# Row maxima read over two neighbouring PSUM banks at once, and two banks for the exponentials

## The edit

The eight banks are declared as four pairs. A max unit now covers two heads: TensorE fills both banks of a pair (0 and 1, or 2 and 3), and VectorE reduces both in one instruction with two outputs per partition. There are 320 units instead of 640, on two pairs. The exponentials rotate over banks 4 and 7. The constants that pace the woven steps are changed so that, per head, the steps come about as often as before.

```diff
-TOPK_FROM, TOPK_EVERY = 20, 3
+TOPK_FROM, TOPK_PER_UNIT = 10, 2 / 3
+AHEAD = 6
+PAIRS = G // 2
-MAX_BANKS = (0, 1, 7)
+EXP_BANKS = (4, 7)
...
-        max_units += [(k, j, a, kc) for j in range(G) for a in range(TPC) for kc in range(c + 1)]
+        max_units += [(k, jj, a, kc) for jj in range(PAIRS) for a in range(TPC) for kc in range(c + 1)]
...
-            if topk and done > TOPK_FROM and (done - TOPK_FROM) % TOPK_EVERY == 0:
+            while topk and topk_done < (done - TOPK_FROM) * TOPK_PER_UNIT:
...
-            if done % 2 == 0 and early:
+            if early:
...
-        bank = [ctx.enter_context(nc.psum_tensor(f"bank{i}", [P, QC], F32)) for i in range(8)]
+        bank_pair = [ctx.enter_context(nc.psum_tensor(f"bank_pair{i}", [P, 2, QC], F32)) for i in range(4)]
+        bank = [bank_pair[i // 2][:, i % 2, :] for i in range(8)]
...
-                    act.activation(probsT[:, n % NP, lo:QC], bank[2 + n % 3][:, lo:QC], ACT.Exp
+                    act.activation(probsT[:, n % NP, lo:QC], bank[EXP_BANKS[n % 2]][:, lo:QC], ACT.Exp
...
-                    dve.reduce_max(part_max[:, k % 3, j, a, kc:kc + 1], bank[MAX_BANKS[n % 3]][:, 0:w], AX.X
+                    dve.reduce_max(part_max[:, k % 3, 2 * jj:2 * jj + 2, a, kc:kc + 1], bank_pair[n % 2][:, :, 0:w], AX.X
...
-                    if n >= 3:
-                        pe.wait_ge(max_read, n - 2)
-                    mm = pe.matmul(bank[MAX_BANKS[n % 3]][:, 0:w], q_stack[0:KROWS, c, h, P * a:P * (a + 1)],
-                                   k_stack[0:KROWS, g, QC * kc:QC * kc + w], start=True, stop=True)
-                    if diagonal:
-                        mm = pe.matmul(bank[MAX_BANKS[n % 3]][:, w - P:w], ident_b[:, :], hide_q[:, :],
-                                       start=False, stop=True, skip_group_check=True)
+                    if n >= 2:
+                        pe.wait_ge(max_read, n - 1)
+                    for i in range(2):
+                        h = G * g + 2 * jj + i
+                        mm = pe.matmul(bank_pair[n % 2][:, i, 0:w], q_stack[0:KROWS, c, h, P * a:P * (a + 1)],
+                                       k_stack[0:KROWS, g, QC * kc:QC * kc + w], start=True, stop=True)
+                    if kc == c:
+                        for i in range(2):
+                            mm = pe.matmul(bank_pair[n % 2][:, i, w - P:w], ident_b[:, :], hide_q[:, :],
+                                           start=False, stop=True, skip_group_check=True)
...
-                    if n >= 3:
-                        pe.wait_ge(probsT_ready, n - 2)
+                    if n >= 2:
+                        pe.wait_ge(probsT_ready, n - 1)
...
-                    pe.wait_ge(max_read, len(max_units))
+                    pe.wait_ge(probsT_ready, G * len(quads))
```

More of the change, by code:

```diff
@@ L86, in schedule @@
     order, side, done, turned = [], [], 0, 0
-    late = []
+    late, topk_done = [], 0
     topk = ([("segment", i) for i in range(3 * ROUNDS)] + [("candidates", 0)] + [None] * 3
@@ L106, in emit_max @@
     def emit_max(n):
-        nonlocal done, turned
+        nonlocal done, turned, topk_done
         for _ in range(min(n, n_max - done)):
@@ L110, in emit_max @@
             done += 1
-            if topk and done > TOPK_FROM and (done - TOPK_FROM) % TOPK_EVERY == 0:
+            while topk and topk_done < (done - TOPK_FROM) * TOPK_PER_UNIT:
                 step = topk.pop(0)
+                topk_done += 1
                 if step:
                     order.append(step)
-            if done % 2 == 0 and early:
+            if early:
                 order.append(early.pop(0))
-            if turned < n_chunks and done == min(first_max[turned + 1] + 5, n_max):
+            if turned < n_chunks and done == min(first_max[turned + 1] + 3, n_max):
                 order.append(("turn_max", turned))
                 turned += 1
-    emit_max(first_max[1] + 12)
+    emit_max(first_max[1] + AHEAD)
     n_exp = waited = steps_done = 0
@@ L125, in schedule @@
         size = TPC * (c + 1)
-        need = first_max[min(k + 2, n_chunks)] + 12
+        need = first_max[min(k + 2, n_chunks)] + AHEAD
         if kt == 0:
@@ L1082, in _ @@
                 if kind == "max":
-                    k, j, a, kc = max_units[n]
+                    k, jj, a, kc = max_units[n]
                     c = chunks[k][1]
@@ L1519, in _ @@
                         pe.wait_ge(stack_in[c], 16 * 9)
-                    h, w = G * g + j, min(QC, P * (TPC * c + a + 1) - QC * kc)
-                    diagonal = kc == c
-                    if n >= 3:
-                        pe.wait_ge(max_read, n - 2)
-                    mm = pe.matmul(bank[MAX_BANKS[n % 3]][:, 0:w], q_stack[0:KROWS, c, h, P * a:P * (a + 1)],
-                                   k_stack[0:KROWS, g, QC * kc:QC * kc + w], start=True, stop=True)
-                    if diagonal:
-                        mm = pe.matmul(bank[MAX_BANKS[n % 3]][:, w - P:w], ident_b[:, :], hide_q[:, :],
-                                       start=False, stop=True, skip_group_check=True)
+                    w = min(QC, P * (TPC * c + a + 1) - QC * kc)
+                    if n >= 2:
[8 more added lines that the diff above has]
+                                           start=False, stop=True, skip_group_check=True)
                     mm.then_inc(max_ps, 1)
@@ L1536, in _ @@
                         pe.wait_ge(max_rows_in[k % 2], 48 * (k // 2 + 1))
-                    if n >= 3:
-                        pe.wait_ge(probsT_ready, n - 2)
+                    if n >= 2:
+                        pe.wait_ge(probsT_ready, n - 1)
                     diagonal = kt >= TPC * c
-                    mm = pe.matmul(bank[2 + n % 3][:, lo:QC], k_stack[0:KROWS, g, P * kt:P * (kt + 1)],
+                    mm = pe.matmul(bank[EXP_BANKS[n % 2]][:, lo:QC], k_stack[0:KROWS, g, P * kt:P * (kt + 1)],
                                    q_stack[0:KROWS, c, h, lo:QC], start=True, stop=True)
                     if diagonal:
-                        mm = pe.matmul(bank[2 + n % 3][:, lo:lo + P], ident_b[:, :], hide_k[:, :], start=False,
+                        mm = pe.matmul(bank[EXP_BANKS[n % 2]][:, lo:lo + P], ident_b[:, :], hide_k[:, :], start=False,
                                        stop=True, skip_group_check=True)
```

## What the kernel has to compute

```python
scores = jnp.einsum('bhgqd,bhkd->bhgqk', qg, k) * scale      # 16 heads, 2048 x 2048
bias = jnp.where(causal, slopes.reshape(KVH, G, 1, 1) * rel, -jnp.inf)
attn = jax.nn.softmax(scores + bias[None], axis=-1)
out = jnp.einsum('bhgqk,bhkd->bhgqd', attn, v)               # then out @ Wo + bo
...
x = x + s * g      # s: attention, g: silu of a mixture of experts (16 experts, each takes 128 tokens)
# second layer: an RWKV recurrence, and a mixture of 8 experts with 2 per token
```

## The kernel as it stood

| what | value |
|---|---|
| median of 3 runs | 956.65 us |
| span of the profiled execution | 954.3 us |
| mean granted clock of TensorE | 0.866 |
| TensorE matmuls busy | 744.1 us (78%) |
| VectorE busy | 645.8 us (68%) |
| ScalarE busy | 488.2 us (51%) |
| row maxima (L1087, VectorE) | 640, 357.5 us |
| exponentials (L881, ScalarE) | 640, 309.2 us |

### Its profile

One profiled execution on the slowest core, in us unless ns is written; L12 is line 12 of the kernel. 1 busy time (PEld: TensorE's weight loads), 2 busy tenths in 40 slices (PEclk: granted clock), 3 DMA queues, 4 the chain that ended last, 5 costly groups with the idle time before them and its releaser, 6 DMA issues.

```text
span 954.3 us, 13924 instructions
## 1 busy us (share of the span) xinstructions
PE 744.1 (78%) x4719; PEld 387.8 (41%) x4719; DVE 645.8 (68%) x1400; ACT 488.2 (51%) x965; POOL 196.9 (21%) x191
## 2 busy tenths in 40 slices
PE   3308027878889899978899999898978679899980
PEld 1107002222222333434354454544433345689880
DVE  6713037999989988758788667554564249678834
ACT  5320002335456677743646567567666535548771
POOL 6800000000000000070040130310100006736671
PEclk9555556799989999999899899898998979879996
DMA  3923240101010101001021120210300241124435
GB/s 86 184 92 92 87 119 5 39 16 25 1 44 1 48 1 49 2 19 30 24 53 39 40 63 23 58 34 17 74 1 2 69 130 36 51 53 68 66 42 140
DMA packets 60206, 48.25 MB, mean 51 GB/s; under 512 B 8194, under 2 KB 54031, under 8 KB 59775
## 3 DMA queue, kind: packets, MB, share of 16 engines
q1 hardware_dynamic: 48248, 37.25, 14.4%
q0 software_dynamic: 11888, 10.10, 7.1%
HBM read 29.79 MB, written 17.33 MB: 49 GB/s over the span
## 4 chain that ended last, share of the span: by engine, by line
PE 42%; DVE 24%; DMA 14%; issue 7%; SPq 5%; ACT 5%; POOL 2%; ACTq 0%; POOLq 0%; DVEq 0%
PE bank L1554 10%; DVE part_max L1087 10%; PE bank L1540 9%; PE bank L1524 8%; DMA k_parts_d<-arena 6%; DMA acc_d<-arena,add_to 3%; PE bank L1482 2%; PE bank L1653 2%; PE bank L1473 2%; DVE routeT L1159 2%; POOL in_segment L762 1%; PE bank L1639 1%; SPq L587 1%; DVE routeT L1157 1%; PE bank L1467 1%
## 5 line engine op out<-in xcount | busy, mean ns | idle before, releaser
L881 ACT ACTIVATE arena<-bank 128x512 f32<-128x512 f32 (+3 forms) x640 | 309.2, 537 | 248.7 <-PE bank L1543 141.9
L1087 DVE TENSOR_REDUCE part_max<-bank 128x1 f32<-128x512 f32 (+3 forms) x640 | 357.5, 603 | 102.8 <-PE bank L1524 75.4
L1524 PE MATMUL bank<-k_stack,q_stack 96*128 96x512 bf16 (+3 forms) x640 | 230.5, 377 | 91.0 <-DVE part_max L1087 57.8
L1540 PE MATMUL bank<-q_stack,k_stack 96*128 96x512 bf16 (+3 forms) x640 | 220.7, 363 | 29.3 <-DMA q_stack<-max_part 18.8
L1554 PE MATMUL bank<-arena,v_aug 128*32 128x512 f32 (+3 forms) x1280 | 157.3, 565 | 0.0
L1524 PEld LDWEIGHTS bank<-k_stack,q_stack 96*128 96x128 bf16 x640 | 65.8, 104 | 172.3 <-DVE part_max L1087 109.5
L1540 PEld LDWEIGHTS bank<-q_stack,k_stack 96*128 96x128 bf16 x640 | 62.5, 101 | 163.1 <-ACT arena L881 88.1
L762 POOL DMA_INDIRECT in_segment<-cand_at_d,row_of x16 | 15.3, 953 | 287.7 <-DVE segment_of L1179 283.1
L779 POOL DMA_INDIRECT sums_d<-arena,token_of x16 | 25.5, 1593 | 210.8 <-DVE arena L1194 208.5
L799 POOL DMA_INDIRECT acc_d<-arena,add_to x39 | 60.9, 1562 | 35.4 <-ACT arena L967 27.9
L1527 PE MATMUL bank<-hide_q,ident_b 128*128 128x128 bf16 x256 | 60.8, 238 | 0.0
(11 more groups left out here) (273 smaller groups left out, 890.1 us busy)
## 6 DMA issues: line engine op xcount, KB each, us to landing
arena<-in_L_ffn_fc_weight_dram SPq DMA_DIRECT2D x32, 256.0 KB, 2.9
q_stack<-q_parts_d SPq DMA_DIRECT2D x12, 384.0 KB
rows_d<-arena SPq DMA_DIRECT2D x3, 890.5 KB, 7.3
q_stack<-rows_d SPq DMA_DIRECT2D x13, 205.5 KB, 2.8
acc_d<-zeros SPq DMA_DIRECT2D x2, 1088.0 KB, 6.9
q_stack<-in_L_ffn_w_dram SPq DMA_DIRECT2D x1, 2048.0 KB, 11.0
arena<-acc_d SPq DMA_DIRECT2D x8, 256.0 KB, 4.5
q_parts_d<-arena SPq DMA_DIRECT2D x4, 384.0 KB, 4.1
```

The source lines that it names most:

```text
L881: act.activation(probsT[:, n % NP, lo:QC], bank[2 + n % 3][:, lo:QC], ACT.Exp).then_inc(probsT_ready, 1)
L1087: dve.reduce_max(part_max[:, k % 3, j, a, kc:kc + 1], bank[MAX_BANKS[n % 3]][:, 0:w], AX.X).then_inc(max_read, 1)
L1524: mm = pe.matmul(bank[MAX_BANKS[n % 3]][:, 0:w], q_stack[0:KROWS, c, h, P * a:P * (a + 1)], k_stack[0:KROWS, g, QC * kc:QC * kc + w], star ...
L1540: mm = pe.matmul(bank[2 + n % 3][:, lo:QC], k_stack[0:KROWS, g, P * kt:P * (kt + 1)], q_stack[0:KROWS, c, h, lo:QC], start=True, stop=True)
```

## Forecast, written ahead of the run

VectorE was taken to bound the attention stage until 357 us, TensorE's ordered list later. The terms 14 + 4 - 8 gave 10 us gained, 14 in all with shorter hand-overs: 942.5 us, range 924 to 962.

## Timing with the edit

Run time went up by 3.0%.

The kernel after the change took 987.73 us, the median of 4 runs, against 957.35 us before (4 runs). The ratio is 1.0304 (95% interval 1.0269 to 1.0339), so it is slower by about 29 us. One of the 4 runs, at 1001.64 us and a lower granted clock, was disturbed: it counts in the median, which is 985.56 us without it, and not in the ratio. The profiled execution has a span of 988.1 us.

The account below looks back on a forecast made before the run.

Parts of the forecast that it names:

- VectorE bounds the attention stage until 357 us, TensorE's list later: Attention stage, about 160 to 740 us: VectorE sets the time from 160 to 357 us, TensorE's ordered list later.
- One read of two banks saves about 150 ns, 48 us of VectorE in all: VectorE's maxima: one instruction over two banks takes about 1.22 us instead of 1.37, some 48 us over 320 pairs.
- 18 us of that lie on the path: Attention stage before 357 us: about 120 pairs' savings on VectorE count, 18 us.
- 14 when TensorE's list is counted: Before 357 us: TensorE has little idle time to give, so VectorE's 18 us may come out nearer 14.
- 4 us of waits: Behind 357 us: a third of the remainder of TensorE's waits for VectorE, 4 us, may go too.
- 4 us of shorter hand-overs: Some more gain from shorter hand-overs, bringing the 10 us gained to 14 in all.
- TensorE's waits for ScalarE grow by 8 us, 0.05 us for each group of four: Attention stage: without the exponentials' third bank, TensorE waits 8 us more for ScalarE, over 160 groups of four.
- the strongest way to the other side: Two exponentials find both banks taken: TensorE waits 0.2 us in 160 groups, 32 us; about 971 us; slower given 0.20.

## Review

### Why the prediction was wrong

The main cause of the measured loss is the exponentials' third bank. With that bank alone taken away, and the maxima left as they were, the kernel took 986.53 us against 956.6, +29.9 us (ratio 1.0315, 1.0268 to 1.0361). The whole change took 987.73 against 957.35 (1.0304, 1.0269 to 1.0339), where 942.5 us had been forecast.

- "VectorE bounds the attention stage until 357 us, TensorE's list later": this held until 262 us, where VectorE was busy 98 of 102 us. From 262 to 357 us it is not shown. There VectorE was busy 88.2 of 95 us and TensorE 88.8, and TensorE's weight loads waited 22.6 us for ScalarE and 16.7 for VectorE. What the step leaves out is that TensorE's list had no slack on ScalarE's side. Before, four exponentials with their maxima took 2.67 us of TensorE's list, and the first reuse of a bank came 1.09 us after its first matmul. With two banks the reuse would come after three matmuls, 0.66 us, while the bank is free again only after 1.08 us. The wait made the same group 3.16 us.
- "One read of two banks saves about 150 ns, 48 us of VectorE in all": right in size. A pair of 512 columns takes 1222 ns where two reads took 1368, and the means of all four widths add up to 46.5 us (224 x 146 + 32 x (142 + 143 + 145) ns). The Trainium skill, "VectorE: DVE Perf Modes", in the section on the TRN2 errata, gives a fixed part and one cycle per element for a read from PSUM, 120 + N cycles at 0.96 GHz; an estimate by it is 1192 ns for the pair and 125 ns saved. The trace agrees in form, with 146 ns.
- "18 us of that lie on the path, 14 when TensorE's list is counted, with 4 us of waits and 4 us of shorter hand-overs besides": too much. With the two banks of a pair read by two instructions and nothing else undone, the kernel lost 4.13% to before where the changed one lost 3.04%, so the read is worth about 10 us here (4 to 16 by the intervals). While VectorE was full, from 160 to 262 us, the changed kernel got through 64 pairs, 128 maxima, where the old one did 121. After that VectorE's saving became idle time (102.8 to 165.5 us before the maxima). TensorE's waits for VectorE did fall, by 34 us on the weight loads, but that shows in no time: pairs with single reads lost 4.13%, where the lost bank (3.15%) and the coarser list (0.63%) account for 3.78. The 4 us of hand-overs had no row behind them. Whether the read would be worth the forecast amount with three exponential banks was not tried: pairs and three such banks need nine banks.
- "TensorE's waits for ScalarE grow by 8 us, 0.05 us for each group of four": this is the step that failed. The bank cost 29.9 us, which is 0.19 us for each of 160 groups on average, and 0.49 us in the group read at full clock; why the average is smaller was not traced. Beside the 8 us stands only ScalarE's sum for a group (2.4 us, where the trace has 2.06 to 2.16 for four in a row), and no round trip of a bank is worked out. What decides is the round trip of one bank against TensorE's work between a matmul and the one that reuses its bank. The forecast did name a 0.2 us wait in each group, 32 us in all, as the strongest way to the other side. That was the mechanism, and its size as an average, but a slower kernel had been given only 0.20, and even this way came to 971 us, with 18 us gained and nothing for the list.
- The coarser list was not in the sum. With the list alone changed, and all banks and reads as before, the kernel took 963.36 us against 956.6, +6.8 us (ratio 1.0063, 1.0035 to 1.0092).

The account, in per cent of the time before: the bank 3.15, the list 0.63 and the paired read -1.09 make 2.69, and 3.04 was measured. The 0.35 left, about 3 us, are within the intervals of the runs; whether the later release of a pair has a part in them was not tried apart. The granted clock does not explain the loss: its mean was 0.866 before and 0.878 after the change.

How far the exponential's length is the cause was tried with only half of each one's columns taken out of PSUM. The kernel with three banks then took 943.67 us and with two 965.2, a loss of 21.5 us in place of 29.9, each with some 4 to 5 us of uncertainty. At full clock the round trip shrank from 1.08 to 0.87 us, by the shorter exponential alone, and still exceeded 0.66 us. Moving the product with the values between the exponentials, and all maxima of a group behind them, did not help: the kernel took 1016.39 us. TensorE's waits for ScalarE fell by 36 us and those for VectorE rose by 40, which does not account for the 31 us lost to the changed kernel; the granted clock was lower too (0.849 against 0.878), and the share of each is not shown. Whether another list would make two banks enough stays open.

### What to carry to other kernels

Before you take a buffer from a rotation, measure one round trip on the timeline, from the producer's start to its next write of the same buffer, and set it against the producer's own work between the two. Comparing the engines' busy sums does not show this: here ScalarE was busy only 51% of the time, and the bank still cost 29.9 us. Where an engine's list is in order and nearly full, a saving on another engine may come out at only a part of its size, here about 10 us of 46.5.

### What the runs showed of the hardware

- From the start of a 512-column matmul to the start of the ScalarE instruction that reads it, 0.42 to 0.43 us passed at full clock, for whole and for half exponentials alike, though one such matmul after another takes only 0.22 us from TensorE. This part is about 40% of the 1.08 us round trip, and half exponentials did not shorten it. The Trainium skill, "TensorE: Matmul & The Clock Gate", section "Single matmul latency", gives (398 + N) / 2.4 ns at full clock for a bf16 matmul over the full array; for 512 columns an estimate by it is 379 ns. The trace has 0.38 us for one matmul, but the ends of matmuls are modelled in it, so the measured bound is the 0.42 us to ScalarE's start.
- One VectorE reduction over two neighbouring banks paid the fixed part once, at all four widths: 1222, 956, 687 and 421 ns where two reads of one bank took 1368, 1098, 830 and 566.
